# Storing mixed Fourier modes channel by channel ahead of a TensorE turn

## What was changed

`o16` is laid out channel first, then part, then ky, where it was part, ky, channel. For a fixed channel, `turn` then reads 64 neighbouring fp16 values in a partition, where it read one in every 32. `high` and `low` write runs of eight values, and read PSUM in the order channel, ky, where neighbouring elements are 32 words apart. Numbers and order of instructions are the same.

```diff
-        o16 = take([2, 2, MODES, C], F16)
+        o16 = take([2, C, 2, MODES], F16)

@@ turn (TensorE)
-                                       o16[:, h, :, :, o].rearrange("p t y -> p (t y)"), turns[r], start=True, stop=True)
+                                       o16[:, h, o, :, :].rearrange("p t y -> p (t y)"), turns[r], start=True, stop=True)

@@ high (ScalarE)
-                act.copy(o16[:, h, 0, k * KYC:(k + 1) * KYC, :].rearrange("p y o -> p (y o)"),
-                         ps_mix[k][:, 0:KYC * C]).then_inc(s_oh, 1)
+                act.copy(o16[:, h, :, 0, k * KYC:(k + 1) * KYC],
+                         ps_mix[k][:, 0:KYC * C].rearrange("p (y o) -> p o y", y=KYC)).then_inc(s_oh, 1)

@@ low (VectorE)
-                dve.tensor_tensor(o16[:, h, 1, k * KYC:(k + 1) * KYC, :].rearrange("p y o -> p (y o)"),
-                                  ps_mix[k][:, 0:KYC * C],
-                                  o16[:, h, 0, k * KYC:(k + 1) * KYC, :].rearrange("p y o -> p (y o)"),
-                                  ALU.subtract).then_inc(s_ol, 1)
+                dve.tensor_tensor(o16[:, h, :, 1, k * KYC:(k + 1) * KYC],
+                                  ps_mix[k][:, 0:KYC * C].rearrange("p (y o) -> p o y", y=KYC),
+                                  o16[:, h, :, 0, k * KYC:(k + 1) * KYC], ALU.subtract).then_inc(s_ol, 1)
```

## The computation

```python
# x: (16, 32, 128, 128) float32
x = x + L0_conv(gn(x), L0_weight)          # depthwise 9x9 Gaussian, edge padding
x = x + L1_conv(gn(x), w_real, w_imag)     # spectral convolution, below

def L1_conv(x, weight_real, weight_imag):
    x_ft = jnp.fft.rfft2(x, norm='ortho')
    x_crop = x_ft[:, :, :32, :32]
    w = weight_real + 1j * weight_imag     # (32 in, 32 out, 32, 32)
    out_modes = jnp.einsum('bixy,ioxy->boxy', x_crop, w)
    out_ft = zeros((16, 32, 128, 65)).at[:, :, :32, :32].set(out_modes)
    return jnp.fft.irfft2(out_ft, s=(128, 128), norm='ortho')
```

## Where the time went without the edit

| what | value |
|---|---|
| time, median of 3 runs | 693.98 us (693.4 to 695.22) |
| the profiled execution: its own time | 691.72 us |
| span of its profile | 690.0 us |
| TensorE busy | 595.9 us, 86% |
| weight loads busy | 448.7 us, 65% |
| VectorE busy | 503.1 us, 73% |
| ScalarE busy | 446.3 us, 65% |
| the chain of waits | TensorE 56%, DMA 20%, VectorE 9%, issue 6%, ScalarE 4% |

### One profiled run, no edit

How to read it: one execution, slowest core, us unless ns; L and a number is a source line. 1 busy time by engine, 2 the same in 40 slices (tenths; PEclk the granted TensorE clock), 3 DMA queues, 4 the chain that set the end, 5 groups by cost and what they waited for, 6 DMA issues and landing times.

```text
span 690.0 us, 17837 instructions
## 1 busy us (share of the span) xinstructions
PE 595.9 (86%) x5819; PEld 448.7 (65%) x5819; DVE 503.1 (73%) x1278; ACT 446.3 (65%) x968; POOL 211.3 (31%) x149
## 2 busy tenths in 40 slices
PE   5999999999999999999999954989989777777730
PEld 3678787778777877878787734888865433333310
DVE  5597887889788878978897569999937555555530
ACT  3877787678767777777787635888777444444420
POOL 0101442334143414332443260000017554545440
PEclk9999999999999999999999995899999999999985
DMA  9367667766776777667763310000019999999999
GB/s 250 109 193 210 198 194 207 218 185 199 212 208 177 200 213 201 192 197 214 199 190 124 123 51 2 4 2 0 1 10 192 198 197 197 197 197 198 197 197 165
DMA packets 177200, 110.74 MB, mean 160 GB/s; under 512 B 4745, under 2 KB 176905, under 8 KB 177161
## 3 DMA queue, kind: packets, MB, share of 16 engines
q1 hardware_dynamic: 143369, 76.70, 39.0%
q0 software_dynamic: 33792, 33.56, 30.7%
HBM read 43.13 MB, written 67.11 MB: 160 GB/s over the span
## 4 chain that ended last, share of the span: by engine, by line
PE 56%; DMA 20%; DVE 9%; issue 6%; ACT 4%; POOL 1%; DVEq 1%; POOLq 0%; SPq 0%; ACTq 0%
DMA out_dram<-wall 19%; PE banks L484 18%; PE banks L493 16%; PE banks L515 9%; PE banks L522 4%; PE banks L451 4%; DVE arena L953 2%; DVE arena L955 2%; ACT arena L641 2%; DVE arena L960 2%; POOL out_dram L410 1%; PE banks L458 1%; DVE arena L941 1%; DVE wall L1005 1%; PE banks L436 1%
## 5 line engine op out<-in xcount | busy, mean ns | idle before, releaser
L656 ACT ACTIVATE arena<-banks,bias_x,norm 128x128 f32<-128x128 f32 x512 | 193.4, 463 | 77.1 <-PE banks L484 75.9
L484 PEld LDWEIGHTS banks<-arena 128*128 128x128 f32 x1024 | 125.0, 191 | 38.3 <-issue 37.3
L484 PE MATMUL banks<-arena 128*128 128x128 f32 x1024 | 140.7, 280 | 0.8 <-ACT arena L641 0.8
L410 POOL DMA_DIRECT2D out_dram<-wall x64 | 82.3, 1286 | 177.2 <-DVE wall L1005 167.9
L493 PE MATMUL banks<-arena 128*128 128x128 f32 x1024 | 135.5, 275 | 0.9 <-ACT arena L656 0.8
L902 DVE TENSOR_TENSOR arena<-arena,banks 128x512 f32<-128x512 f32 x128 | 87.0, 680 | 54.6 <-PE banks L493 53.6
L493 PEld LDWEIGHTS banks<-arena 128*128 128x128 f32 x1024 | 124.6, 192 | 2.0 <-issue 1.0
L609 PE MATMUL banks<-wall,t 128*128 128x512 f16 x384 | 93.8, 380 | 36.5 <-DVE wall L999 36.5
L907 DVE BATCH_NORM_STATS2 stats<-arena 128x6 f32<-128x256 f32 x256 | 98.0, 425 | 4.4
L836 DVE BATCH_NORM_STATS2 stats<-arena 128x6 f32<-128x256 f32 x256 | 93.8, 417 | 0.8 <-DMA arena<-in_x_dram 0.8
L774 ACT ACTIVATE wall<-banks,wout 128x512 f32<-128x512 f32 x64 | 44.0, 688 | 75.7 <-DMA out_dram<-wall 74.0
(11 more groups left out here) (92 smaller groups left out, 710.3 us busy)
## 6 DMA issues: line engine op xcount, KB each, us to landing
arena<-in_x_dram SPq DMA_DIRECT2D x64, 512.0 KB, 5.3
out_dram<-arena SPq DMA_DIRECT2D x128, 256.0 KB, 3.5
out_dram<-wall POOLq DMA_DIRECT2D x64, 512.0 KB, 19.7
arena<-in_w_real_dram SPq DMA_DIRECT2D x32, 128.0 KB
arena<-in_w_imag_dram SPq DMA_DIRECT2D x32, 128.0 KB
tb<-in_tables_band_dram SPq DMA_DIRECT2D x1, 711.0 KB, 4.6
t<-in_tables_dram SPq DMA_DIRECT2D x1, 256.0 KB, 6.1
t<-in_tables_dram SPq DMA_DIRECT2D x1, 176.0 KB, 2.5
```

The source lines that it names most:

```text
L410: pool.dma_start(out_oct(t), ob[:, k, :, :, :].rearrange("p c e w -> p c (e w)"), accum_op=ALU.add).then_inc(s_os[k], 16)
L484: mm = pe.matmul(ps_1[j % 2][:, q * P:(q + 1) * P], xs[:, e, c, :], tband[:, 0, c, :], start=True, stop=True)
L656: ac = act.activation(v[:, j % 2, q, :], ps_1[j % 2][:, q * P:(q + 1) * P], ACT.Identity, bias=bias_x[:, e, c:c + 1], scale=norm[:, e, 1, ...
```

## On the chip

Run time stayed within half a per cent, down by 0.44%.

| | kernel before | with the change |
|---|---|---|
| median of 6 runs | 694.51 us (693.4 to 695.22) | 691.46 us (690.54 to 692.27) |
| ratio, 95% interval | | 0.9956 (0.9944 to 0.9969) |
| profiled execution: its own time, span | 691.72 us, 690.0 us | 692.27 us, 690.6 us |
| TensorE busy, weight loads busy | 595.9 us, 448.7 us | 586.8 us, 437.3 us |
| VectorE busy, ScalarE busy | 503.1 us, 446.3 us | 503.5 us, 445.3 us |

The kernel became faster by 3.05 us in this comparison. The two profiles do not show that by their spans, as executions of one kernel spread by some microseconds (35 of the kernel before, timed later, took 691.94 to 696.25 us); in these two the mixing already began 0.80 us later with the change.

What follows compares the result with a forecast made beforehand. The prediction took VectorE to bound the mixing stage, so faster turns would count only after the last mix. With strided reads and fp16 writes priced at nothing, 693.98 - 0.7 = 693.3 us, range 691.5 to 695.5.

Steps and rivals of the forecast that it cites:

- VectorE bounds the loop: Mixing stage: VectorE, busy 9.50 of 10 us, sets the 2.67 us period; faster turns only add TensorE idle time.
- reading PSUM at a stride of 32 words costs nothing: Mixing stage's copy and subtraction: strided PSUM reads carry no penalty, at 0.81 ns an element on ScalarE, 0.96 on VectorE.
- The way to slower: Mixing stage: VectorE's 32 strided subtractions double their element time, adding 8 us, giving 702 us; chance of slower 0.13.
- What the end of the stage gives: After the last mix: faster turns save at most 0.4 us in each of three rounds, 1.2 us in all; 0.7 taken.

## Looking back

### Why the prediction was wrong

**The main cause.** The change makes the turns faster, the matmuls with which TensorE reorders the mixed modes. Six of them run after the last mix, when VectorE has nothing left to fill, and there the faster turns shorten the chain of turn and ScalarE's copy: from the last mix to the third stage's first matmul it took 9.09 to 9.19 us in four profiles of the kernel before and 7.63 and 7.71 in two with the change, 1.5 us less. With the new layout for the last group alone the stage became 1.0 us shorter, with it for the other seven groups 0.5 us. These 1.5 us are half of the 3.05 measured; the other half is not shown to come from the change.

**That VectorE bounds the loop, so that faster turns become idle time of TensorE: right.** At the full clock a turn went from 1.11 to 0.64 us, and the time from the first mix to the last stayed: 81.90 and 81.86 us. With seven of eight groups in the new layout it was 81.90.

**That reading PSUM at a stride of 32 words costs nothing: right.** VectorE's subtraction took 418 ns before and after, ScalarE's copy 371 and 370. The rows that the prediction reasoned from read PSUM at steps of 16 and 3 words, so what a step of 32 costs was first shown by the changed kernel. The way to slower, doubled subtractions, did not come.

**What the end of the stage gives, at most 1.2 us and taken as 0.7: this step failed.** The place was right, the size was not. The prediction counted three rounds of two turns and two copies after the last mix, held that a round couldn't go under two copies of 0.99 us each, and so allowed 0.4 us a round; of the 1.2 us in all it took 0.7 without a reason. The runs showed 0.5 us a round and 1.5 in all. Two copies in a row take less than twice one: a copy takes 1.01 us there, but six without a break took 5.59, so one starts some 0.92 us after the other. Turns of 0.64 us keep ahead of that, and no copy but the first waits for one. From the start of the first copy to the third stage 6.65 us became 5.65: some 0.8 us of ScalarE's waiting went, and 0.2 us because six copies in a row take 5.59 us where three pairs had taken 5.80. The other 0.5 us lies between the last mix and the first copy, which waits for a turn as well: it began 2.44 to 2.52 us after the mix with the old layout and 1.97 to 2.06 with the new one.

Why a turn became so much faster is in its weight load, 204 ns before and 126 after on average, 205 and 110 at the full clock. The Trainium skill (Advanced Engine Details and Errata, SBUF Cachelines) says that a reader of SBUF needs at least two hits on a 16-byte line to run at full rate. Here a column was 64 bytes from the next before and 2 bytes after, and the times of the load agree with it. No run tried a step in between, so that the line is the reason is argued and not shown.

**The size that was measured.** 693.3 us were predicted with 691.5 to 695.5 as the range, reckoned from 693.98, the median of three runs of the kernel before; 691.46 were measured, 3.05 us below its median of six runs. Of these the profiles account for 1.5. A second comparison, with 12 runs against 35, gave a ratio of 0.9981 (0.9963 to 0.9999), that is 1.3 us (0.1 to 2.6), which holds 1.5; the first ratio's interval (0.9944 to 0.9969, 2.2 to 3.9 us) does not. The kernel with the new layout in its last group alone gave 0.997 (0.9956 to 0.9985), 2.1 us (1.0 to 3.1), with 1.0 us in its profile.

The other 1.5 us of the first comparison were not found in any profile. Which executions it happened to hold may account for them: its six of the changed kernel took 690.54 to 692.27 us, while of twelve later ones eight took 690.84 to 692.06 and four 694.42 to 695.16. By the mean of all executions instead of the median the first comparison gives 3.02 us and the second 1.54. So part of the measured size looks like luck of the sample, but that is not shown: no execution over 693.44 us was profiled, and where the long ones lose their time stays open.

One piece of the spread was seen: the start of the third stage. From its first matmul to the issue of the first output store it took 5.11 us in one profile of the kernel before and 6.27 to 6.29 in three, 5.11 and 6.02 in the two with the change. Two profiles show by what, first the kernel before where it took 6.29 us, then the changed kernel where it took 5.11. Each has the stage's first six products of 512 columns, and a window with the busy us of TensorE, its loads, VectorE, ScalarE, GpSimd and then the granted clock:

```profile
511.62 2.65 PE L609 MATMUL banks<-wall,t 128*128 128x512 f16 x6 [0.97 <-DVE wall L999]
...
512.00:514.00 2.00, 2.00 (x6) 0.67 (x5) 0.16 (x1) 0.69 (x1) 0.00 (x0) 0.50 0.00 0
```

```profile
510.14 1.47 PE L609 MATMUL banks<-wall,t 128*128 128x512 f16 x6 [0.97 <-DVE wall L998]
...
512.00:514.00 2.00, 2.00 (x17) 1.13 (x15) 1.68 (x3) 1.45 (x3) 0.78 (x1) 1.00 0.00 0
```

Around the window with a granted clock of 0.50, which is 1.2 GHz, the six products took 2.65 us; in the other profile, with 1.00 in that window, they took 1.47. (The two windows hold different products, so their counts do not compare.) The longer start fell on either kernel, in three profiles of four and in one of two. It is not put down to the change, and so few profiles can't tell whether the change makes it rarer.

### What to carry to other kernels

A faster piece of an engine that waits in the loop is worth something where the loop ends: count every instance of it that runs after the last iteration of the bounding engine, also those between that iteration and the first instruction of the next in the chain. Price a chain of copies by what a row of them takes and not by the single one: here six took 5.59 us where one takes 1.01. Two half changes, by group, told the two places apart in one profile each, where the time of a run could not. Where a weight load reads its columns at a stride, let the engines that write the operand lay it out for the load, if their evictions cost the same either way, as they did here (418 ns before and after, 371 and 370); a profile shows that at once.

### What the runs showed of the hardware

The strided loads hardly followed TensorE's clock, the contiguous ones did: in the turns below the median load took 208 ns at the low clock and 205 at the high one with the stride, 177 and 110 without. The kernel before, two turns and the windows around them, at a granted clock of 0.50 (1.2 GHz) and 1.00 (2.4 GHz):

```profile
431.87 1.19 PE L572 MATMUL banks<-t,arena 128*64 128x128 f16 x16
...
453.16 1.11 PE L572 MATMUL banks<-t,arena 128*64 128x128 f16 x16
```

```profile
431.80:433.10 1.30, 1.26 (x22) 1.04 (x18) 1.19 (x6) 1.10 (x2) 0.00 (x0) 0.50 0.00 0
453.10:454.30 1.20, 1.17 (x22) 1.00 (x18) 1.11 (x6) 0.91 (x2) 0.00 (x0) 1.00 0.05 14
```

and the kernel after:

```profile
432.67 1.06 PE L572 MATMUL banks<-t,arena 128*64 128x128 f16 x16
...
453.95 0.64 PE L572 MATMUL banks<-t,arena 128*64 128x128 f16 x16
```

```profile
432.60:433.80 1.20, 1.14 (x22) 0.86 (x18) 1.11 (x6) 1.00 (x2) 0.00 (x0) 0.50 0.00 0
453.90:454.70 0.80, 0.69 (x21) 0.50 (x17) 0.74 (x5) 0.52 (x2) 0.00 (x0) 1.00 0.00 0
```

With the stride a turn takes 1.19 us at the low clock and 1.11 at the high one; without it 1.06 and 0.64. So the new layout is worth 0.13 us a turn at the low clock and 0.47 at the high one. What clock the loop was granted shows no clear difference: from 430 to 500 us, two profiles of the kernel before,

```profile
430.00:500.00 70.00, 63.49 (x1673) 58.99 (x1674) 66.66 (x237) 58.30 (x102) 0.00 (x0) 0.90 0.01 2
430.00:500.00 70.00, 63.33 (x1662) 58.90 (x1664) 66.67 (x238) 58.83 (x102) 0.00 (x0) 0.87 0.01 2
```

and two of the kernel after,

```profile
430.00:500.00 70.00, 54.83 (x1666) 49.33 (x1664) 66.65 (x238) 58.40 (x102) 0.00 (x0) 0.79 0.01 2
430.00:500.00 70.00, 53.04 (x1664) 47.72 (x1664) 66.67 (x238) 58.55 (x103) 0.00 (x0) 0.87 0.01 2
```

TensorE's busy time fell by 9 to 10 us in either pair. The mean granted clock fell from 0.90 to 0.79 in the first pair and was 0.87 on both sides of the second, so it is not put down to the change. In the loop a lower clock cost nothing, since VectorE set the period: from the first mix to the last it took 81.86 us at 0.79 and 81.89 at 0.87.
